# Order of the shared feed-forward input tiles around the linear attention

## What was changed

On TensorE the input tiles run as pairs: tiles 0 and 1 follow each other ahead of the linear scores, and tiles 2 and 3 ahead of the linear output product. On VectorE the normalisation of batch b+3 and the gate weights come earlier, and the products of tiles 1 and 3 move beside those of 0 and 2, ahead of the masking of the scores and of the division of the linear output. ScalarE, GpSimd and the DMA queues keep their lists.

```diff
--- before.py
+++ after.py
@@ -781,18 +781,16 @@
                         values(l)
                     if live(b):
                         shared_in(b, p, 0)
+                        shared_in(b, p, 1)
                     if live(l):
                         linear_scores(l)
-                    if live(b):
-                        shared_in(b, p, 1)
                     if live(s):
                         attention_transposes(s)
                     if live(b):
                         shared_in(b, p, 2)
+                        shared_in(b, p, 3)
                     if live(l):
                         linear_output(l)
-                    if live(b):
-                        shared_in(b, p, 3)
                     if live(r):
                         route(r, 1 - p)
                     if live(b):
@@ -1155,24 +1153,21 @@
                         aggregate(s, 0)
                     if live(o):
                         shared_base(o, 1 - p)
+                    if live(s):
+                        normalise(s, 0, h1s[1 - p], xn)
                     if live(b):
                         shared_hidden(b, 0)
-                    if live(s):
-                        normalise(s, 0, h1s[1 - p], xn)
+                        gate_weights(b, p)
+                        shared_hidden(b, 1)
                     if live(l):
                         mask_linear_scores(l)
-                    if live(b):
-                        shared_hidden(b, 1)
-                        gate_weights(b, p)
                     if live(s):
                         split_low(s)
                     if live(b):
                         shared_hidden(b, 2)
+                        shared_hidden(b, 3)
                     if live(l):
                         linear_output(l)
-                    if live(b):
-                        shared_hidden(b, 3)
-                    if live(l):
                         aggregate(l, 1)
                     if live(r):
                         top_two(r)
```

## What the kernel has to compute

```python
h = h + _L0_attn_ref(_layernorm(h), ...)     # linear attention with a forget gate
h = h + _L0_ffn_ref(_layernorm(h), ...)

# linear attention
Mstate = exp_pos[..., None] * cum_kv
numerator = einsum('blm,blmd->bld', q, Mstate)
h = numerator / denominator
normed = (h - mu) / sqrt(var + 1e-05) * gamma + beta
return normed @ Wo

# feed-forward: the shared part beside 8 routed experts
shared = silu(x @ ws_gate) * (x @ ws_up) @ ws_down      # hidden width 768 = 6 tiles of 128
alpha = sigmoid(x @ sg_w + sg_b)
return alpha * shared + (1.0 - alpha) * routed
```

## Baseline

| | before |
|---|---|
| time, median of 3 runs | 3253.99 us (3252.29 to 3254.8) |
| time of the profiled execution | 3259.57 us |
| span of the profile | 3257.7 us |
| PE busy | 2606.4 us (80%) |
| DVE busy | 2058.8 us (63%) |
| ACT busy | 1341.8 us (41%) |
| POOL busy | 964.8 us (30%) |
| mean granted TensorE clock | 0.903 |

### One profiled run, no edit

One profiled execution on the slowest core, in us unless ns is written; L12 is line 12 of the kernel. 1 busy time (PEld: TensorE's weight loads), 2 busy tenths in 40 slices (PEclk: granted clock), 3 DMA queues, 4 the chain that ended last, 5 costly groups with the idle time before them and its releaser, 6 DMA issues. The chain is left out here.

```text
span 3257.7 us, 60008 instructions
## 1 busy us (share of the span) xinstructions
PE 2606.4 (80%) x17032; PEld 1633.8 (50%) x17032; DVE 2058.8 (63%) x5891; ACT 1341.8 (41%) x2567; POOL 964.8 (30%) x1655
## 2 busy tenths in 40 slices
PE   4799989998999869999300004899999999999998
PEld 3677777777777635555200001344445544444554
DVE  4777777777778421111244445888877888878783
ACT  3333333333334312222000001666666666666664
POOL 0333334343434300000477752222222222222210
PEclk7899999999999989999655555999999999999999
DMA  3322222222222267777333422222222222222210
GB/s 114 102 65 80 64 73 73 69 76 66 79 67 77 73 177 189 190 187 190 112 113 103 113 79 63 71 75 71 71 75 74 67 71 74 71 71 72 73 53 20
DMA packets 356803, 293.52 MB, mean 90 GB/s; under 512 B 151984, under 2 KB 312272, under 8 KB 356624
## 3 DMA queue, kind: packets, MB, share of 16 engines
q1 hardware_dynamic: 338192, 254.05, 27.4%
q0 software_dynamic: 18432, 37.77, 3.8%
HBM read 136.68 MB, written 123.57 MB: 80 GB/s over the span
## 5 line engine op out<-in xcount | busy, mean ns | idle before, releaser
L2047 ACT ACTIVATE big<-ps,cst 128x384 int32<-128x384 f32 x1152 | 605.0, 578 | 274.5 <-PE ps L1859 272.1
L2155 DVE TENSOR_REDUCE negmax<-ps 128x1 f32<-128x384 f32 x1152 | 582.2, 547 | 138.8 <-PE ps L1837 105.6
L335 PE MATMUL ps<-ffx,wa_hi 128*128 128x384 f16 x1152 | 377.7, 328 | 2.3 <-DVE ffx L2207 1.5
L1803 PE MATMUL ps<-id,qnat 128*128 128x128 f16 x192 | 17.2, 229 | 384.1 <-DVE qnat L2139 383.6
L1873 PE MATMUL ps<-big 128*32 128x384 f32 x2304 | 247.6, 502 | 0.5 <-ACT big L2047 0.4
L762 PE MATMUL ps<-wdown,gu 128*128 128x192 f32 x1152 | 223.1, 349 | 1.8 <-DVE pos_odd L1105 1.1
L1410 DVE TENSOR_TENSOR gu<-ps,stacks 128x512 f32<-128x512 f32 x56 | 38.7, 692 | 287.4 <-PE ps L1292 287.4
L1292 PE MATMUL ps<-big 128*128 128x512 f16 x840 | 193.2, 383 | 32.8 <-DMA big<-expert_scratch 32.8
L1803 PEld LDWEIGHTS ps<-id,qnat 128*128 128x128 f16 x192 | 11.5, 101 | 404.1 <-DVE qnat L2139 384.1
L762 PEld LDWEIGHTS ps<-wdown,gu 128*128 128x128 f32 x1152 | 208.9, 207 | 2.4 <-issue 1.2
L900 ACT ACTIVATE silu<-ps 128x384 f32<-128x384 f32 x192 | 94.3, 491 | 247.5 <-PE ps L335 247.1
(11 more groups left out here) (335 smaller groups left out, 6324.5 us busy)
## 6 DMA issues: line engine op xcount, KB each, us to landing
big<-expert_scratch SPq DMA_DIRECT2D x56, 384.0 KB, 3.1
routed_y_scratch<-big SPq DMA_DIRECT2D x56, 384.0 KB, 3.4
h_scratch<-h SPq DMA_DIRECT2D x48, 288.0 KB, 2.2
big<-wd_e SPq DMA_DIRECT2D x56, 192.0 KB, 2.8
h2r<-h_scratch SPq DMA_DIRECT2D x32, 288.0 KB, 3.0
base_scratch<-h SPq DMA_DIRECT2D x32, 288.0 KB
big<-base_scratch SPq DMA_DIRECT2D x32, 288.0 KB, 3.3
h_even<-h_scratch SPq DMA_DIRECT2D x32, 288.0 KB, 2.8
```

The costliest lines, as they stand in the source:

```text
L335: last = nc.tensor.matmul(out_, w, a, start=i == 0, stop=i == len(terms) - 1)
L1803: last = nc.tensor.transpose(Q16[q][:, c * N + t * P:c * N + (t + 1) * P], qnat[:, t, c * P:(c + 1) * P], id16[:])
L2047: nc.scalar.activation(pT[n % 12], T[n % 2], ACT.Relu, scale=LOG2E * BITS, bias=cst[:, K_QSC:K_QSC + 1]).then_inc(p_ready.sem, 1)
L2155: nc.vector.tensor_reduce(negmax[:, s % NT, h % 2, h // 2:h // 2 + 1], S[n % 2], AX.X, ALU.max, negate=True).then_inc(max_ready.sem, 1)
```

## On the chip

Slower: a run takes 1.9% more time than it did.

The changed kernel takes 3314.91 us (median of 4 runs, 3313.11 to 3316.66) where the kernel before took 3254.39 us beside it: ratio 1.0187, 95% interval 1.0169 to 1.0204, 60.5 us slower. The prediction said slower, but by 30 us, and its range ended at 3303 us.

A forecast was written before the change was run, and what follows sets the result against it. TensorE was taken to set the pace in the first layer's main loop. 0.87 and 0.2 us, together 1.07 us in 30 steps, gave 32 us, less 2 us: 30 us slower, 3284 us, with 3263 to 3303 us at 8 in 10.

The forecast's parts named there:

- The mechanism of the main loss: First layer's main loop: tile 3 ahead delays the linear output product 1.63 us, then VectorE's normalisation, so TensorE waits longer.
- The term for this wait: TensorE's wait for the normalised linear attention: 1.63 - 0.54 - 0.22 = 0.87 us more in each of 30 steps.
- a wait on GpSimd: On VectorE between division and normalisation: a 0.22 us wait that can be absorbed, so subtracted from the delay.
- The wait for the base product: Tile 1 on TensorE wants its bank before VectorE's base product frees it: about 0.2 us more in each of 30 steps.
- 2 us off the whole: Taken off the 32 us sum for steps of the main loop where TensorE does not wait today.
- The way to the other side: Loop jumps or VectorE's idle time hide the later normalisation, and pairing tiles saves switching: 3242 us; faster given 0.07.
- switching costs on TensorE: Hidden costs between unequal tiles that pairing equal tiles would take away, about 0.4 us a step; part of the 3242 us case.

## Afterwards

### Why the prediction had the right direction and half the size

The kernel got 60.5 us slower, and the main cause is one move. On TensorE the input tile 3 of the shared feed-forward layer now runs ahead of the linear output product instead of behind it. The product therefore ends one tile, 1.62 us, later; VectorE's division and normalisation of its result follow later by nearly as much; and TensorE, which has only the router, two tiles and a transposition left to do, stands idle for them. This wait grew by 1.43 us in each of some 30 steps, 43 us in all. With tile 3 alone put back the kernel took 3258.81 us beside 3256.21 us for the kernel before (ratio interval 0.9999 to 1.0018), and with tile 3 alone moved it took 3307.73 us, 51.5 us more than the same 3256.21 us.

**The mechanism of the main loss was right.** The prediction named this chain, from the later product over VectorE to TensorE's wait ahead of the output transposes, and said slower. TensorE's wait there grew from 5.2 to 42.4 us over 26 steps.

**The term for this wait was too small: 0.87 us predicted, 1.43 us measured for each step.** The prediction took three numbers from one step: 1.63 us later, less 0.54 us for VectorE's product of tile 3 with its up part, which leaves the stretch from division to normalisation, less 0.22 us for a wait on GpSimd. The stretch from division to normalisation shortened far less than the 0.76 us subtracted. The chosen step was not typical: its stretch is 5.35 us, with the wait on GpSimd, while the other 25 steady steps have 5.04 or 5.05 us and no such wait. The next step of the kernel before, on DVE, shows it:

```profile
763.02 0.16 DVE L1043 TENSOR_SCALAR den<-ps 128x3 f32<-128x3 f32 x1 [1.08 <-PE ps L706]
...
764.22 0.88 DVE L958 BATCH_NORM_STATS2 st<-hn 128x6 f32<-128x192 f32 x3
765.01 0.54 DVE L1125 TENSOR_TENSOR gu<-ps,silu 128x384 f32<-128x384 f32 x1
765.47 0.31 DVE L965 BATCH_NORM_AGGREGATE mv<-st 128x2 f32<-128x6 f32 x3
765.69 0.15 DVE L1070 COPY logit<-ps 128x24 f32<-128x24 f32 x1
...
767.26 0.56 DVE L1125 TENSOR_TENSOR gu<-ps,silu 128x384 f32<-128x384 f32 x1
...
768.07 0.96 DVE L971 TENSOR_SCALAR xn<-hn,mv,rstd 128x192 f32<-128x192 f32 x3
```

768.07 - 763.02 is 5.05 us. In the changed kernel the stretch of a step on DVE runs from 762.43 (division) over 764.66 (aggregation, behind 0.15 us of idle time) to 767.26 (normalisation), 4.83 us. That is one of the two steps of the loop, and it got 0.21 us shorter (5.04 us before); the other one takes 4.90 us and got only 0.15 us shorter.

The product of tile 3 was worth less than its duration, too. In the step before the change the next instruction starts 0.46 us behind it (765.01 to 765.47), and it covers the time in which the aggregation would wait for the statistics: without it the aggregation waits 0.15 us for them, at 764.66. The aggregation starts 2.45 us behind the division before the change (763.02 to 765.47) and 2.23 us behind it after (762.43 to 764.66), and from there on both take 2.60 us. What is left of 0.54 us is 0.22 us. So the sum should have read 1.62 - 0.2 = 1.42 us, or 43 us in 30 steps. The kernel with TensorE's new order and VectorE's old one has the 5.04 us again and took 3318.8 us, 62.6 us more than the kernel before. So the moves on VectorE are no part of the loss; by the trace they save 0.2 us a step, which the two times cannot tell from nothing.

**The wait for the base product was seen, but counted twice as often as it comes.** Tile 1, now right behind tile 0, needs a PSUM bank that VectorE frees with its last instruction (the base product) on the output of the batch before. The prediction gave this 0.2 us in each of 30 steps, 6 us, and took 2 us off the whole. It is 0.21 us in a typical step that has it, and TensorE's weight loads show it 15 times in 900 us, that is in about every second step. That makes about 3 us; with tiles 0 and 1 still one behind the other, VectorE's earlier moves kept and tile 3 put back the kernel was 2.6 us slower than before, which is not clear of the noise.

**A cost was missing altogether: the clock behind the wait, 13 us.** The longer wait is 1.59 to 1.67 us in the 26 steady steps. Behind it the granted clock of TensorE fell to its lower level in 7 of them, and once more behind 2.05 us at the end, and such a fall costs 1.65 us (6.04 against 4.38 us for the same work behind the wait). In a stretch of 5 us behind the wait the granted clock was 0.66 of full speed; before the change it was 1.00 at the same place, behind a wait of 0.20 us. The trace of before had the price to read: the same loop has the lower level behind another wait there, of 4.21 us, where twelve matmuls take 4.05 instead of 2.11 us. With matmuls on constants put into the wait, so that 0.45 to 0.53 us of it stayed idle, the low clock was gone from this place in all 26 steady steps, the instruction that TensorE waits for came no sooner, and the kernel was 47.9 us slower than the one before instead of 60.5 us. The levels agree with the Trainium skill (TensorE: Matmul & The Clock Gate, What's actually happening), which states that the array is gated to 1.2 GHz when it was idle and runs at 2.4 GHz when busy, and that no ratio between the two was seen in the kernels measured there: the same matmul pairs start 0.64 us apart at the lower level (771.34 to 771.98) and 0.33 us apart at the full one (760.27 to 760.60, with the wait filled).

The pieces add up within what the runs can tell: 43 us of longer wait, 3 us at the base product and 8 x 1.65 = 13 us of low clock are 59 us, with 60.5 us between the medians and 57.1 us between the profiled spans. The 13 us are what the falls at this place cost; the net loss by the clock is not measured as closely, since falls at the other wait change with them (10 of 12 steps instead of 12), and with the wait filled 8.6 us came back within the steady loop and 12.6 us in the whole kernel. Without the clock the forecast's sum, with its other terms put right (43 and 3 us), would have been 3300 us, inside the stated range.

**The way to the other side did not come.** The prediction's strongest one was that the loop hides the later normalisation and that pairing equal tiles saves switching costs on TensorE of 0.4 us a step. Nothing hid it: the shorter step of the loop went from 30.65 to 32.34 us, 1.69 us more, of which 1.42 us are the wait and 0.21 us the base product. With tiles 0 and 1 paired and tile 3 in its old place the kernel was not faster (3258.81 against 3256.21 us), and the tiles' matmuls start 0.16 us apart within tiles and from tile 2 to tile 3.

### What to carry to other kernels

Where an engine's list is fixed and it has caught up with another one, work that stands between a result and its use is slack for the other engine. Taking it out lengthened the wait here by its whole duration, less only what the consumer's chain got shorter: 1.62 - 0.2 us. The chain got shorter by less than the 0.54 us of the instruction that left it, since the next instruction had started 0.46 us behind that one, and since it had covered a wait (0.15 us of idle time stand in its place). The Trainium skill (Perfetto Trace Analysis, Optimization Strategy) says to find the gaps on the engine in question, see what blocks there, and make those dependencies start sooner or complete faster; this change did the opposite, and the trace agrees: the gap at the output transposes went from 0.18 to 1.59 us in one step of the loop and from 0.20 to 1.67 us in the other.

Read a chain in several steps before sizing it: one step in 26 had a wait that the rest did not have, and it happened to be the one that was read. And where a change adds idle time on TensorE, add a term for the clock behind it, from the granted clock of stretches that already follow such a wait.

### What the runs showed of the hardware that was not expected

An idle time of about 1.6 us was followed by the lower clock in 7 of 26 steps and not in the other 19, with the same order of instructions. The 26 steps are 13 turns of a loop of two steps, and all 7 falls stand in the same one of the two, where the wait is 1.59 or 1.60 us; behind the 1.65 to 1.67 us of the other there is none. It is the same with tile 3 alone moved (5 of 13 and 0 of 13) and with VectorE's old list (7 of 13 and 0 of 13, behind 1.80 to 1.82 us in both). So the length of this one wait does not decide it. Idle times of 0.45 to 0.53 us were followed by it in none of 26. What decides within the 13 stays open.
